# Conditional residual layers in split fp32: the expert products move behind row 2, the input transfers are cut anew

### Which function is being tuned?

```python
# layer 0: x is (8, 128, 512), E = 8 experts of rank 16, top 2 of them per token
base   = einsum('btd,od->bto', x, W)
logits = einsum('btd,ed->bte', x, Wr) + 5.0 * one_hot(language_ids)
gates  = softmax over the two largest logits, scattered back to the 8 experts
h      = einsum('btd,erd->bter', x, A)
x      = x + base + 2.0 * einsum('bter,bte,eor->bto', h, gates, B)
# layer 1: eight int32 matrices wq (512 x 512) are summed into the weight
dW = einsum('i,ijk->jk', scale * wscale, wq) + dot(scale, wzp)
b  = bias + einsum('i,ij->j', scale * bscale, bq) + dot(scale, bzp)
x  = x + einsum('bsi,oi->bso', x, weight + dW) + b
```

### What was edited?

- The input `xw` no longer holds `ag`. Chunks of rows 1 to 3 hold W0 and x (512 KB instead of 580 KB each). `ag` and the expert output matrices `be` come in one transfer `agbe` (528 KB) behind row 3 and ahead of `small`, x1, w1 and wq; before, `be` came behind the first two pieces of wq.
- Row 0 comes as x with the last 128 columns of W0 (320 KB), then the other 384 columns (192 KB). Before: x with `ag` (324 KB), then all of W0 (256 KB).
- Every transfer reads or writes an array of its own in DRAM, or a contiguous block of one; the output has the order half, row, partition, token.
- TensorE starts with the split products of row 0, in an order that follows the pieces; then rows 1 and 2, then all expert products of both halves, then row 3. The transposes of the first half's gated values come one output column earlier in the second half's products. There are eight warm-up matmuls instead of seven.
- VectorE copies three of the four column blocks of W0's high part in row 1, ScalarE the fourth. The split of `be` is done ahead of the second half's x, before the sums of wq.
- ScalarE takes the first two expert tiles out of PSUM ahead of adding the shift to w1.

```diff
-            sp.dma_start(xw[:, 0, D:XW], xw_t[:, 0, D:XW]).then_inc(x0k0_in, 16)
-            sp.dma_start(xw[:, 0, 0:D], xw_t[:, 0, 0:D]).then_inc(w0k0_in, 16)
+            sp.dma_start(xwf[:, FIRST:2 * D], x0k0_t).then_inc(x0k0_in, 16)
+            sp.dma_start(xwf[:, 0:FIRST], w0k0_t).then_inc(w0k0_in, 16)
             for k in range(1, KC):
-                sp.dma_start(xw[:, k, :], xw_t[:, k, :]).then_inc(xw_in[k], 16)
+                sp.dma_start(xw[:, k, :, :], xw_t[k - 1]).then_inc(xw_in[k], 16)
+            sp.dma_start(agbe[:, :], agbe_t).then_inc(agbe_in, 16)
             sp.dma_start(small[:, :], small_t).then_inc(small_in, 16)
...
-                    if j == 1:
-                        sp.dma_start(be[:, :], be_t).then_inc(be_in, 16)
...
 # ScalarE
                 act.wait_ge(w0_diag, k)
-                nc.scalar.copy(w0_hi[:, k, :], w0[:, k, :]).then_inc(w0_hi_s, 1)
+                c = slice(P, 2 * P) if k == 1 else slice(0, D)
+                nc.scalar.copy(w0_hi[:, k, c], xw[:, k, 0, c]).then_inc(w0_hi_s, 1)
+            act.wait_ge(agbe_in, 16)
             act.wait_ge(small_in, 16)
             nc.scalar.copy(sif[:, :], si[:, :]).then_inc(sif_s, 1)
+            nc.scalar.copy(be_hi[:, :], be).then_inc(be_hi_s, 1)
             for k in range(KC):
                 act.wait_ge(x1_in[k // 2], 16)
                 split_x(1, k)
+            evacuate(0)
+            evacuate(1)
             act.wait_ge(shift_s, 1)
             add_shift(0)
-            for n in range(TILES):
+            for n in range(2, TILES):
                 evacuate(n)
...
 # VectorE
+            dve.wait_ge(x0k0_in, 16)
+            nc.vector.tensor_copy(w0_hi[:, 0, FIRST:D], xw[:, 0, 0, FIRST:D]).then_inc(w0_first_hi, 1)
+            dve.wait_ge(w0_first_hi, 1)
+            nc.vector.tensor_tensor(w0_lo[:, 0, FIRST:D], xw[:, 0, 0, FIRST:D], w0_hi[:, 0, FIRST:D].bitcast(fp32),
+                                    ALU.subtract).then_inc(w0_first_lo, 1)
             x_low(0, 0)
...
             language_bias()
+            dve.wait_ge(be_hi_s, 1)
+            nc.vector.tensor_tensor(be_lo[:, :], be, be_hi[:, :].bitcast(fp32), ALU.subtract).then_inc(be_lo_s, 1)
             for k in range(KC):
                 x_low(1, k)
...
             for i in range(3, 5):
                 add_pair(0, i)
-            dve.wait_ge(be_hi_s, 1)
-            nc.vector.tensor_tensor(be_lo[:, :], be[:, :], be_hi[:, :].bitcast(fp32), ALU.subtract).then_inc(be_lo_s, 1)
             hgT_low(0)
...
 # TensorE
-            for k in range(KC - 1):
-                expert_rows(k)
-                l0_rows(k)
-            expert_rows(KC - 1)
+            pe.wait_ge(w0_first_hi, 1)
+            pe.wait_ge(x_hi, 1)
+            first(w0_hi, KC - 1, act_hi, True)
+            pe.wait_ge(w0_first_lo, 1)
+            first(w0_lo, KC - 1, act_hi)
+            pe.wait_ge(x_lo, 1)
+            first(w0_hi, KC - 1, act_lo)
+            pe.wait_ge(w0_first_hi, 2)
+            for m in (1, 2):
+                first(w0_hi, m, act_hi, True)
+                first(w0_hi, m, act_lo)
+            pe.wait_ge(w0_first_hi, 3)
+            first(w0_hi, 0, act_hi, True)
+            first(w0_hi, 0, act_lo)
+            pe.wait_ge(w0_lo_s, 1)
+            for m in range(KC - 1):
+                first(w0_lo, m, act_hi)
...
+            by_products(1, (2, 3, 0, 1))
+            by_products(2, range(KC))
+            pe.wait_ge(agbe_in, 16)
+            for n in range(TPH):
+                experts(n)
             for j in range(2):
                 pe.wait_ge(x1_in[j], 16)
             for n in range(TPH, TILES):
                 experts(n)
-            l0_rows(KC - 1)
+            l0_rows(3)
             pe.wait_ge(hx_out, 5)
             pe.wait_ge(x_lo, 2 * KC)
             for k in range(KC):
                 l0_step(1, 0, k)
-            pe.wait_ge(hx_out, 6)
-            for k in range(KC):
-                l0_step(1, 1, k)
             pe.wait_ge(hx_out, TILES)
             pe.wait_ge(ident_s, 1)
             transpose_hg(0)
+            for k in range(KC):
+                l0_step(1, 1, k)
             for k in range(KC):
                 l0_step(1, 2, k)
```

More of the change, by code:

```diff
@@ L23 @@
 AG = ER + E
-XW = 2 * D + AG
 PAIRS = KC // 2
@@ L30, with cond_resid_kernel @@
 SF = 3 * NW + KC
-WARM = 7
-XW = 2 * D + AG
-def cond_resid_kernel(nc, xw_t, x1_t, be_t, w1_t, wq_t, small_t, out_t):
+WARM = 8
+FIRST = D - P
+def cond_resid_kernel(nc, x0k0_t, w0k0_t, xw_t, x1_t, agbe_t, w1_t, wq_t, small_t, out_t):
     fp32 = mybir.dt.float32
@@ L51, in sem @@
             return ctx.enter_context(nc.semaphore(name))
[L55 to L58, removed]
+        xw = sb("xw", [P, KC, 2, D])
+        xwf = xw[:, 0, :, :].rearrange("p t c -> p (t c)")
         x1 = sb("x1", [P, KC, TH])
-        be = sb("be", [P, D])
+        agbe = sb("agbe", [P, KC * AG + D])
+        ag = agbe[:, 0:KC * AG].rearrange("p (k c) -> p k c", k=KC)
+        be = agbe[:, KC * AG:KC * AG + D]
         act_hi = sb("act_hi", [P, 3, KC, TH], f32r)
@@ L119, in cond_resid_kernel @@
         xw_in = [sem(f"xw_in{k}") for k in range(KC)]
-        be_in = sem("be_in")
+        agbe_in = sem("agbe_in")
         x1_in = [sem(f"x1_in{j}") for j in range(2)]
@@ L142, in cond_resid_kernel @@
         w0_first_hi = sem("w0_first_hi")
+        w0_first_lo = sem("w0_first_lo")
+        w0_second_hi = sem("w0_second_hi")
         w0_lo_s = sem("w0_lo_s")
@@ L172, in x_of @@
         def x_of(h, k):
-            return x0[:, k, :] if h == 0 else x1[:, k, :]
+            return xw[:, k, 1, :] if h == 0 else x1[:, k, :]
         block = ctx.enter_context(nc.Block())
@@ L183, in load_wq @@
                         sp.wait_ge(dw[k], 2 * (j - WQ_SLOTS + 1))
-                q, d = j // QUADS, 2 * (j % QUADS)
-                sp.dma_start(wq[:, j % WQ_SLOTS, :, :], wq_t[:, q, d:d + 2, :]).then_inc(wq_in[j], 16)
-            sp.dma_start(xw[:, 0, D:XW], xw_t[:, 0, D:XW]).then_inc(x0k0_in, 16)
-            sp.dma_start(xw[:, 0, 0:D], xw_t[:, 0, 0:D]).then_inc(w0k0_in, 16)
+                sp.dma_start(wq[:, j % WQ_SLOTS, :, :], wq_t[j]).then_inc(wq_in[j], 16)
+            sp.dma_start(xwf[:, FIRST:2 * D], x0k0_t).then_inc(x0k0_in, 16)
+            sp.dma_start(xwf[:, 0:FIRST], w0k0_t).then_inc(w0k0_in, 16)
             for k in range(1, KC):
-                sp.dma_start(xw[:, k, :], xw_t[:, k, :]).then_inc(xw_in[k], 16)
+                sp.dma_start(xw[:, k, :, :], xw_t[k - 1]).then_inc(xw_in[k], 16)
+            sp.dma_start(agbe[:, :], agbe_t).then_inc(agbe_in, 16)
             sp.dma_start(small[:, :], small_t).then_inc(small_in, 16)
             for j in range(2):
-                sp.dma_start(x1[:, 2 * j:2 * j + 2, :], x1_t[:, 2 * j:2 * j + 2, :]).then_inc(x1_in[j], 16)
+                sp.dma_start(x1[:, 2 * j:2 * j + 2, :], x1_t[j]).then_inc(x1_in[j], 16)
             for q in range(PAIRS):
-                sp.dma_start(w1[:, q, :], w1_t[:, q, :]).then_inc(w1_in[q], 16)
+                sp.dma_start(w1[:, q, :], w1_t[q]).then_inc(w1_in[q], 16)
                 for j in range(q * QUADS, (q + 1) * QUADS):
                     load_wq(j)
-                    if j == 1:
-                        sp.dma_start(be[:, :], be_t).then_inc(be_in, 16)
             for n, (h, o, c) in enumerate(OUT_PIECES):
                 sp.wait_ge(out_s, n + 1)
-                sp.dma_start(out_t[:, h, o, c], xw[:, o, h * D + c.start:h * D + c.stop]).then_inc(out_stored, 16)
+                sp.dma_start(out_t[h, o, :, c], xw[:, o, h, c]).then_inc(out_stored, 16)
             sp.wait_ge(out_stored, 16 * len(OUT_PIECES))
@@ L244, in _ @@
                 pool.wait_ge(xw_in[k], 16)
-                dg = w0[:, k, k * P:(k + 1) * P]
+                dg = xw[:, k, 0, k * P:(k + 1) * P]
                 nc.gpsimd.tensor_tensor(dg, dg, ident[:, :], ALU.add).then_inc(w0_diag, 1)
@@ L311, in _ @@
                 nc.scalar.activation(wts[:, :, j], gap[:, :], ACT.Sigmoid, scale=sign).then_inc(wts_s, 1)
-            act.wait_ge(be_in, 16)
-            nc.scalar.copy(be_hi[:, :], be[:, :]).then_inc(be_hi_s, 1)
             add_shift(1)
@@ L330, in _ @@
                 b = L1_BANK[h][o] if n < LAST_PIECE else LAST_BANK[n - LAST_PIECE]
-                nc.scalar.activation(xw[:, o, h * D + c.start:h * D + c.stop], bank[b][:, 0:c.stop - c.start], ACT.Identity,
+                nc.scalar.activation(xw[:, o, h, c], bank[b][:, 0:c.stop - c.start], ACT.Identity,
                                      bias=b1[:, o:o + 1]).then_inc(out_s, 1)
@@ L349, in w0_low @@
             def w0_low(k):
-                nc.vector.tensor_tensor(w0_lo[:, k, :], w0[:, k, :], w0_hi[:, k, :].bitcast(fp32),
+                nc.vector.tensor_tensor(w0_lo[:, k, :], xw[:, k, 0, :], w0_hi[:, k, :].bitcast(fp32),
                                         ALU.subtract).then_inc(w0_lo_s, 1)
@@ L433, in _ @@
             nc.vector.memset(zeros[:, :], 0.0).then_inc(zeros_s, 1)
+            dve.wait_ge(x0k0_in, 16)
```

(67 more changed lines are left out.)

### Where does the old version spend its time?

One profiled execution on the slowest core, in us unless ns is written; L12 is line 12 of the kernel. 1 busy time (PEld: TensorE's weight loads), 2 busy tenths in 40 slices (PEclk: granted clock), 3 DMA queues, 4 the chain that ended last, 5 costly groups with the idle time before them and its releaser, 6 DMA issues.

```text
span 65.9 us, 890 instructions
## 1 busy us (share of the span) xinstructions
PE 62.1 (94%) x307; PEld 51.2 (78%) x307; DVE 43.8 (66%) x96; ACT 26.8 (41%) x50; POOL 11.4 (17%) x26
## 2 busy tenths in 40 slices
PE   2999999999999999999999999999999999999940
PEld 1379897988999888888877778888888788888920
DVE  1039078999599989988998999999999530000000
ACT  5330188798623220621169428300003305944720
POOL 4000045989400000000009501300000000000000
PEclk9999999999999999999999999999999999999999
DMA  0899999999999999999991000000000000695462
GB/s 0 256 389 360 329 329 340 425 432 432 401 441 430 403 420 445 417 427 427 417 398 80 0 0 10 0 0 0 0 0 0 0 0 0 226 379 190 159 239 80
DMA packets 4035, 15.30 MB, mean 232 GB/s; under 512 B 576, under 2 KB 832, under 8 KB 3008
## 3 DMA queue, kind: packets, MB, share of 16 engines
q1 hardware_dynamic: 4032, 15.26, 59.0%
HBM read 13.16 MB, written 2.10 MB: 231 GB/s over the span
## 4 chain that ended last, share of the span: by engine, by line
PE 94%; ACT 1%; DVE 0%; issue 0%
PE bank L483 20%; PE bank L485 19%; PE bank L484 19%; PE bank L508 17%; PE bank L517 12%; PE bank L546 5%; PE bank L536 1%; ACT xw L331 1%; DVE zeros L433 0%
## 5 line engine op out<-in xcount | busy, mean ns | idle before, releaser
L378 DVE SCALAR_TENSOR_TENSOR w<-wq,wcoef,w 128x512 f32<-128x512 int32 x32 | 21.8, 745 | 0.9 <-DMA wq<-wq_t 0.8
L483 PE MATMUL bank<-act_hi,w_hi 128*128 128x512 f32 (+1 forms) x52 | 19.7, 380 | 0.0
L485 PE MATMUL bank<-act_hi,w_lo 128*128 128x512 f32 (+1 forms) x52 | 19.4, 374 | 0.0
L484 PE MATMUL bank<-act_lo,w_hi 128*128 128x512 f32 (+1 forms) x52 | 19.4, 373 | 0.0
L483 PEld LDWEIGHTS bank<-act_hi,w_hi 128*128 128x128 f32 x52 | 9.8, 188 | 2.2 <-DVE act_lo L424 0.3
L485 PEld LDWEIGHTS bank<-act_hi,w_lo 128*128 128x128 f32 x52 | 9.8, 188 | 1.8
L484 PEld LDWEIGHTS bank<-act_lo,w_hi 128*128 128x128 f32 x52 | 9.8, 188 | 1.7
L331 ACT ACTIVATE xw<-bank,b 128x512 f32<-128x512 f32 (+1 forms) x9 | 5.7, 641 | 5.6 <-PE bank L485 5.5
L346 DVE TENSOR_TENSOR act_lo<-xw,act_hi 128x512 fp32r<-128x512 f32 x4 | 3.1, 771 | 5.5 <-ACT act_hi L268 5.4
L286 ACT CAST act_hi<-bank 128x512 fp32r<-128x512 f32 x8 | 4.6, 589 | 5.2 <-PE bank L485 4.9
L290 ACT CAST w_hi<-w 128x512 fp32r<-128x512 f32 x4 | 2.5, 623 | 10.2 <-DVE w L378 10.2
(11 more groups left out here) (60 smaller groups left out, 62.9 us busy)
## 6 DMA issues: line engine op xcount, KB each, us to landing
wq<-wq_t SPq DMA_DIRECT2D x8, 1024.0 KB, 14.5
out_t<-xw SPq DMA_DIRECT2D x7, 256.0 KB, 2.1
xw<-xw_t SPq DMA_DIRECT2D x3, 580.0 KB, 7.3
x<-x_t SPq DMA_DIRECT2D x2, 512.0 KB, 9.1
w<-w_t SPq DMA_DIRECT2D x2, 512.0 KB, 13.8
xw<-xw_t SPq DMA_DIRECT2D x1, 324.0 KB, 3.0
xw<-xw_t SPq DMA_DIRECT2D x1, 256.0 KB, 3.2
be<-be_t SPq DMA_DIRECT2D x1, 256.0 KB, 13.4
```

Source lines behind the costliest of these rows:

```text
L378: nc.vector.scalar_tensor_tensor(w1[:, q, c], wq[:, j % WQ_SLOTS, i % 2, c], wcoef[:, i:i + 1], w1[:, q, c], ALU.mult, ALU.add).then_inc(d ...
L483: nc.tensor.matmul(dst, w_hi, a_hi, start=first, stop=False)
L484: nc.tensor.matmul(dst, w_hi, a_lo, start=False, stop=False)
L485: return nc.tensor.matmul(dst, w_lo, a_hi, start=False, stop=last)
```

### What were the times without the change?

| What | Value |
|---|---|
| median of three runs | 67.92 us (67.79 to 68.45) |
| the profiled execution's own time | 67.89 us |
| its span in the trace | 65.9 us |
| TensorE busy | 62.1 us, 94% of the span |
| VectorE busy | 43.8 us, 66% |
| ScalarE busy | 26.8 us, 41% |
| warm-up matmuls on zeros (line 546) | x7, 3.2 us in all, first at 1.19 us |
| expert products (line 517) | x32 and x32, 5.0 and 3.9 us |
| chain that ended last | TensorE 94%, ScalarE 1% |
| HBM read, written | 13.16 MB, 2.10 MB |

### What did the forecast say?

The prediction took TensorE to bound the kernel. Some 0.4 us lost at the front, 0.4 us back from later waits and 0.2 us more if contiguous blocks move faster summed to about 67.7 us, range 67.0 to 68.4.

### What happened to the run time?

The kernel now needs 0.85% less time.

| | before | after |
|---|---|---|
| median of 22 runs | 68.07 us (67.69 to 68.65) | 67.66 us (66.92 to 68.22) |
| ratio, 95% interval | | 0.9915 (0.9888 to 0.9941) |
| the profiled execution's own time, its span | 67.89 us, 65.9 us | 67.13 us, 65.3 us |
| TensorE busy | 62.1 us | 61.4 us |

The kernel is 0.85% faster, 0.58 us of 68.07. Every ratio here leaves out executions that fell in a slower state of the chip and compares with runs of the kernel before taken beside them, so it is not the quotient of the two medians printed with it.

A forecast was written before the change was run, and what follows sets the result against it.

The forecast's parts named there:

- TensorE bounds the kernel, and time moves only by its gaps and its start: Whole kernel: TensorE runs almost without a gap to 63.4 us; only start, gaps and slow-clock work can move the time.
- Row 0's products start near 4.6 us and end near 7.85: Front: the first split product waits for ScalarE's 0.62 us copy of x, starts near 4.6; row 0 ends near 7.85.
- Row 1 lands near 7.6 us and TensorE stalls 0.4 us: Front: 136 KB less brings row 1 from 8.01 to near 7.6 us; x's 0.62 us copy leaves a 0.4 us stall.
- The two waits at 35.3 and 51.3, about 0.25 us each beyond a usual step, can give 0.4 us back: TensorE's chain at 35.28 and 51.34: two waits on VectorE, each about 0.25 us beyond 0.23; 0.4 us counted back.
- wq lands about 0.6 us later, which cancels the 0.69 us of be's split, so VectorE's end moves little: VectorE: be's 0.69 us split moves ahead of the wq sums, but wq lands about 0.6 us later than 17.61.
- Late gates could make the earlier transposes stall: Strongest slower case: gates delayed with wq reach the transposes late; stalls of 0.8 and 0.4 us, about 69.0; slower 0.13.
- faster blocks: Transfers: 0.2 us more comes back if the contiguous blocks move faster.

### Why was the prediction near in its time and wrong in some of its steps?

The main cause of the gain: TensorE transposes the first half's gated values one output column (2.7 us of its work) earlier. VectorE works through a fixed order: five pairs of weight sums, the low part of the transposed gates, three more pairs, then the low part of layer 0's output, then the rest of the sums. Before, it stood still 0.50 us for the transposed gates, and everything behind was late, so TensorE waited for VectorE at 35.3 and at 51.3 us. That edit alone, made to the kernel before, gave a ratio of 0.9894 (0.9838 to 0.9951) and cut the stretch from row 3's split products to the last output from 42.67 to 41.97 us; the whole change gave 0.9915 and 42.00. The changed kernel without that edit had a ratio of 1.0011 (0.9971 to 1.0052) and 42.68 us.

- *TensorE bounds the kernel, and time moves only by its gaps and its start.* Right: the 0.67 us behind the front (the part up to row 3's split products) is 0.41 us won from the wait at 35.3 on and 0.29 from the wait at 51.3 on, less 0.03 ahead of them.
- *Row 0's products start near 4.6 us and end near 7.85.* Right: 4.67 and 7.87.
- *Row 1 lands near 7.6 us and TensorE stalls 0.4 us.* Wrong. It landed at 6.57 and there was no stall; the front ended at 20.73 us, 0.04 later than before. The estimate counted only the 136 KB that no longer go ahead. One landing is rough: with the same transfers it was 6.49 in the trace with be's split put back and 5.68 in the one with the transposes put back. With the changed kernel's transfers put back into strided slices it was 7.21, and 7.11 with be's split put back as well, so the blocks were worth 0.54 us or more here; given to the kernel before, they moved it only from 8.01 to 7.82. The rest, some 0.8 us from 8.01 to 7.21, came with the smaller chunks, where 0.4 had been counted; their fewer bytes and shorter rows were not tried apart. The front itself ended at 20.98 and 20.82 us in those two traces, and the old front at 20.67 to 20.93 in three: a loss of 0.4 shows in none, and 0.04 is within what executions differ by.
- *The two waits at 35.3 and 51.3, about 0.25 us each beyond a usual step, can give 0.4 us back.* Right in the place, short in the size: the steps went from 0.50 and 0.48 us to 0.24 and 0.23, and with the late products behind them 0.41 and 0.29 us came back.
- *wq lands about 0.6 us later, which cancels the 0.69 us of be's split, so VectorE's end moves little.* Wrong in the number and in the reason. The sums of wq started 0.38 us earlier (17.23 instead of 17.61), and VectorE's low part of w1 came 0.64 us earlier. But neither term was the one that counted. With be's split put back alone, nothing was lost behind the front (42.00 us). With only the transfers of the kernel before put into blocks of their own, VectorE reached its wait 0.43 us earlier and waited that much longer (0.91 instead of 0.50 us).
- *Late gates could make the earlier transposes stall.* The edit that mattered stands in the prediction only as a risk, and the forecast gave it no gain. The 0.50 us that VectorE waited for the transposed gates could have been read from the trace of the kernel before; the prediction priced VectorE's work and not that wait.

So a gain of 0.2 us was forecast and 0.58 measured. By the traces the front cost 0.04 us instead of 0.4, and behind it 0.67 us came back, where 0.4 for the waits and 0.2 for faster blocks had been counted. That 67.66 us lies so near the forecast 67.7 is in part luck: the forecast took its 0.2 us off a median of 67.92, and over 22 runs the kernel before took 68.07.

One thing stays open. The changed kernel with be's split and the strided transfers both put back had a ratio of 0.9953 (0.9917 to 0.9988), though in its trace the last output began at 63.36 us, just as before. The two traces may not stand for the same place in their spreads: the traced execution of the kernel before took 67.89 us, 0.28 below the median of 68.17 of its runs beside these, while the traced one here took 67.77 and its median was 67.80. That would account for the ratio, but no run shows it.

### What carries over to other kernels?

An engine that runs in a fixed order passes on the latest of its waits: before adding up the work that is taken from it, look for the row with an idle time ahead of it and ask who releases that row. Here a 0.50 us wait on VectorE hid everything saved ahead of it (when wq came 0.43 us earlier, the wait grew to 0.91 us), and moving four short transposes ahead of twelve products on TensorE was worth the whole gain (ratio 0.9894 alone), where all the rest of the change without it showed no gain (1.0011). Two savings can also each be without effect alone and still form the margin together: here the split of be and the blocks that bring wq earlier could each be undone with no loss behind the front (42.00 us both times), but with both undone the wait at 51.3 us was back (0.50 instead of 0.23).

### What did the runs show of the hardware?

In one stretch, blocks of their own in DRAM moved data faster with rows of the same length. From 8.6 to 16 us (the last three columns are the granted clock, the share of the DMA engines and GB/s), the changed kernel, then the same with its transfers out of strided slices:

```profile
8.60:16.00 7.40, 7.40 (x46) 6.60 (x45) 6.49 (x11) 6.04 (x13) 5.11 (x13) 1.00 1.03 423
```

```profile
8.60:16.00 7.40, 7.40 (x45) 6.50 (x44) 7.12 (x13) 5.89 (x13) 5.28 (x10) 1.00 1.01 394
```

The engines were fully busy in both, at 423 and 394 GB/s. In the old kernel the blocks gave 418 instead of 389. The loss of 7% does not grow with the distance of the rows: it lies between 9 and 12 us (357, 350 and 338 GB/s in the three microseconds instead of 401, 421 and 414), where the last of row 3, agbe and x1 are on their way, the strided ones in rows 8 and 16 KB apart, and from 16 to 23.4 us, where wq moves in rows 64 KB apart, the strided kernel had 424 GB/s beside 423. What causes it stays open. The Trainium skill, page "DMA: Bandwidth & Descriptors", section "Latency and other measured facts", tells of lower rates where rows lie large powers of two apart, 512 KiB and more; no run here has rows that far apart.

The first products after the warm-up cost a different time in each of three traces. The eight expert products at 4.36 us took 1.50 us in the trace of the kernel before, 1.61 when only its transfers were put into blocks (from 4.35 us) and 1.81 when only its transposes came earlier, where eight take 0.93 later; TensorE's code up to there is the same in all three. The warm-ups start 0.43 us apart for 512 columns, 1.19 columns a nanosecond, which fits the lower of the clock's two levels, 1.2 GHz; the later products start 0.23 us apart, 2.2 columns a nanosecond, near the upper, 2.4 GHz. The granted clock in the profile's rows reads 1.00 throughout, so it does not show this change. The Trainium skill, page "TensorE: Matmul & The Clock Gate", section "What's actually happening", calls the number of matmuls at the low clock variable from run to run; these three traces, with 1.50, 1.61 and 1.81 us, fit that. The end of the old front lay between 20.67 and 20.93 us in them, which is why the stretch behind the front was compared and not the ends.
